# A graph network's weighted layer: sums of gathered messages, before and after they are made products with dense weighted matrices of 144 sources

**Profiler page.** The page is one execution under the profiler, slowest core; times in us unless marked ns, Lnnn a source line. Parts: engine busy times, 40 slices in busy tenths (PEclk is TensorE's granted clock), DMA queues, the critical chain, the costliest instruction groups (busy, mean ns, idle before and its releaser), DMA issues. The chain is left out here.

```text
span 6441.6 us, 115669 instructions
## 1 busy us (share of the span) xinstructions
PE 3666.2 (57%) x27862; PEld 2870.0 (45%) x27863; DVE 4108.0 (64%) x11121; ACT 1238.9 (19%) x3929; POOL 3600.3 (56%) x3398
## 2 busy tenths in 40 slices
PE   4377778778778778740017686554432222210988
PEld 3234555555555555530017686554432222210977
DVE  8888877777777777769630577775554444432333
ACT  0023444444444444420010000000000000000111
POOL 0025777777777777740230277777777777763000
PEclk5588887887888887865559655555555555555999
DMA  1001211211111211127509344443333233321977
GB/s 25 2 20 35 63 53 51 63 53 52 61 54 52 63 53 52 61 78 286 182 17 426 108 99 100 102 95 78 87 76 71 58 69 69 69 50 62 386 292 269
DMA packets 459644, 634.91 MB, mean 99 GB/s; under 512 B 342019, under 2 KB 397479, under 8 KB 426087
## 3 DMA queue, kind: packets, MB, share of 16 engines
q1 hardware_dynamic: 347202, 493.86, 23.4%
q0 software_dynamic: 106624, 86.11, 6.5%
q10 hardware_dynamic: 5670, 53.26, 2.2%
HBM read 420.15 MB, written 212.81 MB: 98 GB/s over the span
## 5 line engine op out<-in xcount | busy, mean ns | idle before, releaser
L414 POOL DMA_INDIRECT sorted_rows<-rows,place_i x1568 | 1813.7, 1157 | 801.3 <-issue 462.6
L1349 POOL DMA_INDIRECT gathered_rows<-feature_table,gather_index x1568 | 1579.3, 1007 | 501.5 <-issue 463.0
L1435 PE MATMUL block_total<-attr_half,block_hot 128*128 128x65 f32 x4048 | 876.2, 418 | 320.0 <-DMA attr_half<-in_edge_attr_dram 304.5
L1435 PEld LDWEIGHTS block_total<-attr_half,block_hot 128*128 128x128 f32 x4048 | 867.2, 332 | 329.0 <-issue 309.9
L595 PE MATMUL part<-high,low 128*128 x3520 | 916.8, 392 | 118.3 <-DVE high L466 109.7
L466 DVE TENSOR_TENSOR high<-iota_g,window_keys 128x1568 f16 x880 | 850.8, 967 | 0.3
L580 PE MATMUL count_rows<-counts,lo_rows_f 128*128 128x49 f32 x3136 | 718.5, 320 | 0.0
L1393 DVE TENSOR_SCALAR block_hot<-iota_f,block_keys 128x128 f32<-128x128 f32 x2024 | 502.7, 302 | 183.5 <-PE block_total L1435 61.4
L595 PEld LDWEIGHTS part<-high,low 128*128 x3520 | 379.6, 108 | 484.9 <-issue 347.9
L580 PEld LDWEIGHTS count_rows<-counts,lo_rows_f 128*128 128x128 f32 x3136 | 579.5, 230 | 25.2 <-issue 21.0
L1404 DVE TENSOR_TENSOR_SCAN gathered_rows<-same_src,sum_carry,gathered_rows 128x32 f32<-128x32 f32 x3136 | 578.2, 266 | 6.3
(11 more groups left out here) (352 smaller groups left out, 5510.7 us busy)
## 6 DMA issues: line engine op xcount, KB each, us to landing
piece_round<-slabs SPq DMA_DIRECT2D x98, 1568.0 KB, 9.1
slabs<-slab SPq DMA_DIRECT2D x49, 1568.0 KB
piece_conv<-slabs SPq DMA_DIRECT2D x49, 1568.0 KB, 23.0
attr_half<-in_edge_attr_dram SPq DMA_DIRECT2D x184, 352.0 KB
scanned<-scan_out ACTq DMA_DIRECT2D x8, 6272.0 KB, 29.7
scanned<-gathered_rows SPq DMA_DIRECT2D x49, 1024.0 KB, 5.1
scan_rows<-sorted_rows SPq DMA_DIRECT2D x8, 3430.0 KB, 29.6
sorted_rows<-rows,place_i POOLq DMA_INDIRECT x1568
```

The lines of the kernel that those rows point to most:

```text
L414: pool.indirect_dma_start(sorted_rows[:, :], bass.IndirectOffsetOnAxis(ap=place_i[:, h, u:u + 1], axis=0), rows[:, h, u, :], None).then_in ...
L1349: pool.indirect_dma_start(got[b][:, j, :], None, table[:, :], bass.IndirectOffsetOnAxis(ap=index[b][:, j:j + 1], axis=0)).then_inc(gathere ...
L1435: nc.tensor.matmul(total[b][:, :], hot[:, j, :], attr[j // HALF][:, j % HALF, :], start=False, stop=True, skip_group_check=True).then_inc( ...
```

**Starting point.**

- time, median of 3 runs: 6442.04 us (6427.77 to 6444.42)
- span of the profiled execution: 6441.6 us
- mean granted TensorE clock: 0.685
- scan_messages, 3641 to 5755 us: 2114 us
- rank_and_build with its window loop, 322 to 2850 us: 2528 us
- PE / DVE / ACT / POOL busy, of the span: 57% / 64% / 19% / 56%

**Computes.**

```python
def _L2_gnn_ref(x, edge_index, edge_weight, eps):
    row, col = (edge_index[0], edge_index[1])
    w = jnp.where(row != col, edge_weight, jnp.zeros_like(edge_weight))
    msgs = w[:, None] * x[col]
    agg = jax.ops.segment_sum(msgs, row, num_segments=x.shape[0])
    return (1.0 + eps[0]) * x + agg
...
h = jnp.maximum(_layernorm(x, axis=-1), 0.0)
x = x + _L2_gnn_ref(h, edge_index, edge_weight, L2_gnn_eps)
h = jnp.maximum(_layernorm(x, axis=-1), 0.0)
x = x + _L3_gnn_ref(h, edge_attr_64, src, dst, L3_gnn_w_msg, L3_gnn_b_msg, L3_gnn_w_ih, L3_gnn_w_hh, L3_gnn_b_ih, L3_gnn_b_hh)
```

**Patch.**

**scan_messages goes; weighted_sums takes its place** (L1485 to L1828 of the changed kernel). The edges, sorted by source, lie in windows of three sources. A pass takes 48 windows, 144 sources, and up to 128 edges of each. For every window PE multiplies a matrix that holds each edge's weight in the column of its target's low seven bits (128 x 128) with one that holds a one in the column of its target's block and source (128 x 147). The result is a dense matrix of weights, 144 sources against 6272 targets, and 49 f32 products with it and h give the 64 sums of each source. The weight is split into three 16-bit parts, so each window takes three products, 144 in a pass.

In each pass POOL fetches one row of 128 edge records per window, by one gather (L1614); PE turns them (L1776); DVE makes eight small keys (L1697 to L1708) and, in four batches of 12 windows, the comparisons equal (L1716) and high (L1718) and the first weighted part (L1723). ACT makes the second part by 12 scaled copies a batch (in batch 0 DVE does, L1721), and POOL the third by one product a batch (L1630). ACT copies the 16 filled banks of PSUM to the dense matrix, and the finished sums (copy_agg); POOL adds these to weighted_agg (L1623). The f32 products of a pass (L1802) run in the next one. The plan of passes (which rows, which sources, how many) is made in edge_statistics_layer: 44 chunks of 144 sources, and a further pass for a chunk while one of its windows holds more than 128 edges.

**The sums of edge_attr_64** are now scans, since the targets are sorted: 125 runs of 1600 edges, in 32 steps of 50 edges; 64 scans of 50 elements (L1731) stand in two halves in each of the 32 passes that carry a step. find_dst_runs loads dst and compares neighbours; locate_runs is called a second time, for targets; finish_weighted gathers the ends of the runs. If a target were smaller than the one before it, a flag (unsorted) makes two loops in finish_weighted run over all 49 blocks and 32 chunks, with comparisons and f32 products; else they run once, over one block and one chunk, and the result is multiplied by 0.

**Around it:** a sorted row holds src, key, low bits and weight in place of src, dst and weight (prepare_keys); scan_sorted no longer makes dst_sorted and w_sorted, and has ACT copy the last three columns out as edge_records; find_ranges loses blk_table; the table store goes.

```diff
+            step(nc.vector.tensor_tensor(w_p, src_p, key_p, ALU.not_equal))
+            step(nc.vector.tensor_tensor(w_p, w_p, raw_w[:, :], ALU.mult))
...
-                nc.vector.tensor_copy(g["dst_sorted"][:, k * J:(k + 1) * J], dst_c)
-                step(nc.vector.tensor_tensor(differs[:, :], src_c, dst_c, ALU.not_equal))
-                step(nc.vector.tensor_tensor(g["w_sorted"][:, k * J:(k + 1) * J], w_c, differs[:, :], ALU.mult))
...
+            pool.iota(pass_i[:, :], pattern=[[1, QM]], base=0, channel_multiplier=0).then_inc(pass_iota, 1)
...
+        def passes(engine, name, body, between=None):
+            body(0, 0, None, 0)
+            body(1, 1, None, 1)
+            with engine.Fori(0, SCANS) as i:
+                for b in range(2):
+                    body(2 * i + 2 + b, b, 2 * i + b, 2)
+            if between is not None:
+                between()
+            count = one_value(nc, g["pass_count"][0:1, 0:1], name, LEAST, MOST)
+            with engine.Fori(SCANS, count) as i:
+                for b in range(2):
+                    body(2 * i + 2 + b, b, None, 2)
+            return 2 * count + 1
...
+            def body(q, b, scan, since):
+                pool.wait_ge(turned_ready, q + 1)
+                fetch(q + 2, b)
+                for j in range(NBATCH):
+                    pool.wait_ge(equal_ready, q * NBATCH + j + 1)
+                    pool.tensor_tensor(low[2][j % 2][:, :, :, :], equal[j % 2][:, :, :, :], pair_keys(third_w[b], j, P),
+                                       ALU.mult).then_inc(third_made, 1)
+                    if j == 2 and since:
+                        add(q - 1, 1 - b)
...
+            def body(q, b, scan, since):
+                second(q, b, 1)
+                act.wait_ge(agg_ready, q + 1)
+                for n in range(4):
+                    copy(q, b, n)
+                second(q, b, 2)
+                for n in range(4, 8):
+                    copy(q, b, n)
+                second(q, b, 3)
+                for n in range(8, 12):
+                    copy(q, b, n)
+                if since:
+                    copy_agg(q - 1, 1 - b)
+                for n in range(12, 16):
+                    copy(q, b, n)
...
+            def batch(q, b, j):
+                k = j % 2
+                dve.wait_ge(bank_ready, q * BANKS + 4 * j - 4 + AHEAD)
+                if j == 0:
+                    dve.wait_ge(keys_ready, q + 1)
+                nc.vector.tensor_tensor(equal[k][:, :, :, :], iota(P), pair_keys(row[b], j, P), ALU.is_equal
+                                        ).then_inc(equal_ready, 1)
+                nc.vector.tensor_tensor(high[k][:, :, :, :], iota(KEYS), pair_keys(column[b], j, KEYS), ALU.is_equal)
+                dve.wait_ge(equal_ready, q * NBATCH + j + 1)
+                if j == 0:
+                    nc.vector.tensor_tensor(low[1][k][:, :, :, :], equal[k][:, :, :, :], pair_keys(second_w[b], j, P),
+                                            ALU.mult)
+                nc.vector.tensor_tensor(low[0][k][:, :, :, :], equal[k][:, :, :, :], pair_keys(first_w[b], j, P),
+                                        ALU.mult).then_inc(made, 1)
...
+            def body(q, b, scan, since):
+                batch(q, b, 0)
+                batch(q, b, 1)
+                if scan is not None:
+                    scans(scan, b, 0, D // 2)
+                batch(q, b, 2)
+                take_keys(q + 1, 1 - b)
+                if scan is not None:
+                    scans(scan, b, D // 2, D)
+                batch(q, b, 3)
+                if scan is not None:
+                    keep_carry(scan, b)
...
+            def build(q, j):
+                k = j % 2
+                pe.wait_ge(made, q * NBATCH + j + 1)
+                if j:
+                    pe.wait_ge(second_made, q * (NBATCH - 1) + j)
+                pe.wait_ge(third_made, q * NBATCH + j + 1)
+                for n in range(4):
+                    pe.wait_ge(bank_copied, q * BANKS + 4 * j + n + 1)
...
+            def body(q, b, scan, since):
+                build(q, 0)
+                build(q, 1)
+                turn(q + 1, 1 - b)
+                if since:
+                    apply(q - 1, 1 - b, 0, 24)
+                build(q, 2)
+                if since:
+                    apply(q - 1, 1 - b, 24, NB)
+                build(q, 3)
...
+        def rounds(name):
+            return [one_value(nc, g["rounds"][0:1, c:c + 1], name, 1, most) for c, most in ((0, NB), (1, STEPS2))]
```

More of the change, by code:

```diff
@@ L37 @@
 NB = NPAD // P
-HGRP = 22
 TPAD = DT + WGRP
@@ L616, in _, with scan_sorted @@
                             window(i, (h * RG + u) // 2, before)
-def scan_sorted(nc, g, sorted_rows, scanned, carries):
+def scan_sorted(nc, g, sorted_rows, scanned, carries, records):
     J = 196
@@ new lines, in _ @@
+            pool.sem_inc(agg_added, 3)
+            pool.iota(offset_i[:, :], pattern=[[KEYS, CW]], base=0, channel_multiplier=0).then_inc(consts, 1)
+            for b in range(2):
+                pool.memset(rec[b][:, :, :], 0.0).then_inc(blank, 1)
+            pool.wait_ge(blank, 2)
+            for b in range(2):
+                fetch(b, b)
+            pool.memset(agg[:, :], 0.0).then_inc(cleared, 1)
+            pool.wait_ge(cleared, 1)
+            last = passes(pool, POOL, body)
+            add(last, 1)
@@ L1353, in _, with second @@
+            for b in range(2):
+                pool.wait_ge(gathered[b], last * 8 + 24)
         @block.scalar
         def _(act):
-            with act.Fori(0, STEPS // U) as i:
-                before, _ = load_ranges(nc, g["blk_table"], ACTE, i * U, U, MOST)
-                for b in range(U):
-                    act.wait_ge(used, before[b + 1] * HGRP + HGRP)
-                    nc.scalar.copy(g["attr_sum"][:, bass.ds((i * U + b) * (D + 1), D + 1)], total[b][:, :]
-                                   ).then_inc(copied, 1)
+            def second(q, b, j):
+                act.wait_ge(equal_ready, q * NBATCH + j + 1)
+                for w in range(GB):
+                    last = nc.scalar.mul(low[1][j % 2][:, w // 2, :, w % 2], equal[j % 2][:, w // 2, :, w % 2],
+                                         second_f[b][:, j * GB + w:j * GB + w + 1])
+                last.then_inc(second_made, 1)
@@ new lines, in scans @@
+            def scans(k, b, first, last):
+                if first == 0:
+                    dve.wait_ge(attr_in[b], (k - b) * 8 + 16)
+                    dve.wait_ge(carry_ready, k + 1)
+                for f in range(first, last):
+                    end = nc.vector.tensor_tensor_scan(got[b][:, :, f], same_dst[:, bass.ds(k * J2, J2)], got[b][:, :, f],
+                                                       carry[:, f:f + 1], ALU.mult, ALU.add)
+                if last == D:
+                    end.then_inc(scans_done, 1)
@@ L1469, in weighted_layer, with turn @@
-def weighted_layer(nc, g, table, scanned, carries, eps, edge_attr_64):
+            def turn(q, b):
+                pe.wait_ge(gathered[b], (q - b) * 8 + 16)
+                if not isinstance(q, int) or q:
+                    pe.wait_ge(rest_ready, q)
+                for c in range(3):
+                    last = nc.tensor.transpose(turned[:, c * P:(c + 1) * P], rec[b][:, :, c], g["ident"][:, :])
+                last.then_inc(turned_ready, 1)
+            def build(q, j):
[6 more added lines that the diff above has]
+                    pe.wait_ge(bank_copied, q * BANKS + 4 * j + n + 1)
+                    for w in range(3):
+                        pair, side = divmod(3 * n + w, 2)
+                        for part in range(3):
+                            last = nc.tensor.matmul(bank[n][:, w * KEYS:(w + 1) * KEYS], low[part][k][:, pair, :, side],
+                                                    high[k][:, pair, :, side], start=part == 0, stop=part == 2,
+                                                    skip_group_check=True)
+                    last.then_inc(bank_ready, 1)
@@ L1471, in weighted_layer @@
+            pe.sem_inc(bank_ready, AHEAD)
+            pe.sem_inc(agg_ready, 2)
+            turn(0, 0)
+            last = passes(pe, PE, body, between)
+            apply(last, 1, 0, NB)
+def weighted_layer(nc, ctx, g, records, scanned, carries, dst, eps, edge_attr_64):
+    agg = ctx.enter_context(nc.sbuf_tensor("weighted_agg", [P, NCH * CSRC], F32))
+    g["attr_sum"] = agg[:, 0:NB * (D + 1)]
     with Scope(nc) as keep:
```

788 lines of the change are left out of this document (542 added, 246 removed).

**Estimate beforehand.** Scan_messages (2114 us) was taken to go at POOL's rate of issuing gathers. From 6441.6 us, its replacement by passes of 1824 us gave -290 and the rest +31: 6183, so 6180 us, range 5900 to 6470.

**Effect.** The kernel now needs 5.5% less time.

The changed kernel takes 6085.56 us in the median (6082.48 to 6091.69, 4 runs), the kernel before 6443.23 us in the same session: a ratio of 0.9448 (95% interval 0.9435 to 0.9462). The forecast was 6180, its range 5900 to 6470. The sign and the mechanism held; the gain, 358 us, is 96 us larger than forecast. The profiled execution has a span of 6083.4 us, against 6441.6.

A forecast was written before the change was run, and what follows sets the result against it.

The forecast's parts named there:

- What bounds the kernel before: In scan_messages, POOL's rate of issuing 1568 gathers sets the pace, 2050 of 2114 us; DVE and PE lie under it.
- POOL's product: In weighted_sums, each two-operand product of 1536 elements (L1630) takes 2.7 us, bounds 1.45 to 3.5.
- Rival A: POOL's product in weighted_sums is dear; from 4.8 us each the kernel is slower, at 6 us 6590; chance 10%.
- The exclusion both ways: In the passes, DVE's two-input SBUF operations and POOL's products hold each other up; 6.2 us a scan pass.
- rival B: DVE is not held while POOL multiplies in the passes: 5950, or some 5850 with products at 1.45 us; chance 20%.
- The tail of the first product: In a scan pass, the first POOL product's end falls into DVE's row and adds 0.8 us.
- The chain: In a scan pass, from batch 3's equal through ACT, POOL and PE to the next batch 1: 12.9 us.
- The pass without scans: In weighted_sums' later passes, the same chain, batch work, exclusion and PE's now-showing f32 products take 35 us each.
- the f32 product: On PE, each of a pass's 49 products of 144 columns takes 0.35 us, 17 us in all.
- rival C: PE stays at 1.2 GHz (0.50) in the passes, giving near 7150 us; chance 3%.
- The ends of the stage: In weighted_sums: start 9 us, first two passes 50, and the last pass's f32 products 17.
- The rest: Everything outside the replaced stage, from prepare_keys to finish and barriers, adds 31 us together.

The follow-up runs named there:

- run 1: The changed kernel with one spare, unread POOL product of L1630's size behind batch 1's product in each of the 32 passes with scans: 6166.16 us.
- Run 4: The changed kernel with all 49 f32 products of a pass written to the first 64 rows of their bank, not alternating halves: 6162.85 us.
- run 7: The changed kernel without the two general loops in finish_weighted for targets out of order: 6077.28 us.
- run 3: The changed kernel with POOL's add of the sums (L1623) behind the fourth product instead of ahead of it: 6011.95 us.

**Why the prediction was right, and where it was off.**

*What bounds the kernel before* agrees with the result: POOL's gathers went, and the 2114 us of the stage with them. That the gathers set its pace rests on the earlier trace rows; no run takes them out alone.

*POOL's product*, the term with the widest bounds (1.45 to 3.5), came out at 2.75 us where it runs alone; 2.7 was taken. The estimate by the Trainium skill (GPSIMD Engine Reference, section 3.1), 3.4, was too high for these 16-bit operands. Rival A, from 4.8 us on, is out.

*The exclusion both ways*, which only POOL's waits had suggested, is shown by run 1 and by the 3.50 of L1723; rival B is out. Its size was 6.2 us a pass by the forecast; the trace has 2.55 in batch 1 and 2.1 at the keys, 4.7. The tail of the first product, 0.8 in the sum, cost nothing: that product runs while DVE waits for PE.

*The chain* was put at 12.9 behind the comparison's 0.95, 13.85 from its start, and took 15.0. ACT's scaled copies are 3.65 / 12 = 0.30 us, not 0.25, and batch 3 mostly ran near half clock (4.32 us of weight loads in the pass shown, granted clock 0.50, where 2.45 to 4.9 was the bound). These two errors and that of the exclusion nearly cancel: 40.2 us a pass for 41.2, 32 us in all.

*The pass without scans* is the step that failed: "PE's f32 products, which now show ... I take 35". It took 27.3, and 12 of them make 92 of the 128 us by which the stage was forecast too long. The mis-sized term is the f32 product, taken at 0.35 us (0.30 to 0.40) from L1702 and L1704; it is 0.25 by itself, below the bound, and 0.13 in pairs. That products which write different halves run beside each other stood in no row of before, and I did not ask what the alternation of halves in the code was worth. Run 4 gives it back: with 0.25 the passes take 33.1, near the forecast. By an estimate from these figures 0.35 would add 49 x 0.1 = 4.9 us more, to 38, so the forecast's other terms of this pass were some 3 us too low; no run shows which. The clock, 0.88 in such a pass where scan_messages had 0.50, leaves rival C out.

*The ends of the stage* (start, first passes, last products) came to 74 us for 76, the scans' carries to 7.6 for 10.

*The rest* was +31 and is +60. find_dst_runs and what stands with it cost 8 us more (its load took 17 us from its issue, not 9), prepare_keys 6, the finish 6 (the clearing of general_sums holds a gather too, which was not in the sum). count_sources, whose code is unchanged, counts for 177.1 us in all nine traces with the changed code and 172.2 in the one of before; the prediction had it at nothing, and why it is longer is open. rank_and_build is 8.2 us longer than the 2554.7 us of the trace of before; in the nine traces with the changed code it takes 2543.6 to 2568.2, so that is no effect of the change. These errors took 29 us from a gain that was 128 larger.

**What to carry to other kernels.**

Work given to a second engine is free only if the first can go on meanwhile: here 2.75 us on POOL cost DVE up to 2.6 of standing still, and PE a later batch 3, for what DVE does in 0.87, and taking it back gave 366 us. Before moving work to POOL, look in the trace for POOL operations that end a fixed time behind a DVE operation, and price the move as if both stood in one queue. When several small products follow each other on PE, ask into which rows they write: two halves in turn took 0.13 us each, one half 0.25.

**What the runs showed of the hardware that was not expected.**

The exclusion is not a matter of two inputs alone, as the prediction had it from the earlier trace rows. DVE's clearing of 3136 elements (L1954, 2.67 us, no input), with three one-input operations behind it, held a gather of POOL for 3.0 us (run 7), and the conversion of 48 f32 elements with one input (L1702) was held by POOL's product for 2.1 us, while L1697 to L1700, which read their records from PSUM, went on beside it:

```profile
4407.93 4.39 POOL L1630 TENSOR_TENSOR low<-equal,third_w 128x1536 bf16<-128x1536 bf16 x1 [8.79 <-DVE equal L1716]
...
4409.64 0.25 DVE L1697 SCALAR_TENSOR_TENSOR key_beyond<-turned_records,pass_base,window_offset 128x48 f32<-128x48 f32 x1
4409.82 0.18 DVE L1699 CAST first_w<-turned_records 128x48 bf16<-128x48 f32 x1
...
4410.05 2.32 DVE L1702 TENSOR_SCALAR pass_column<-key_beyond 128x48 f16<-128x48 f32 x1
```

The Trainium skill (SBUF — State Buffer, section Who interferes with whom) names casts and tensor_scalar operations in a two-port mode among what takes the shared ports; L1702 agrees, though no row says in which mode it ran. It has two-input operations contend with POOL's reads and infers that the issue of its DMAs is not held by them; here L1967, a comparison with two inputs, held a gather to 7.56 us, and the measurement decides. The gather reads its indices (dst_end_i) itself, so whether that read or the issue is what waited is not shown. POOL's wait can also be longer than one operation of DVE: 8.08 us in run 3, through eight of them, in 23 passes of 32.
